# Cross attention: the softmax reciprocal taken of one column of each 32x32 block between two VectorE turns

### What is the reference?

```python
def _L0_xattn_ref(latents, context, cos, sin, ...):      # 16 heads of 64
    q = (lat @ Wq).reshape(b, n, HEADS, DHEAD).transpose(0, 2, 1, 3)
    k, v = jnp.split(ctx @ Wkv, 2, axis=-1)
    ...
    k = apply_rope(k, cos[None, None], sin[None, None])
    attn = jnp.einsum('bhnd,bhsd->bhns', q, k) * scale
    attn = jnp.clip(attn, -11.0, 11.0)
    attn = jax.nn.softmax(attn, axis=-1)
    out = jnp.einsum('bhns,bhsd->bhnd', attn, v)
    return out.transpose(0, 2, 1, 3).reshape(b, n, INNER) @ Wo + bo
```

### What was edited?

The reciprocal of 128x512 sums, in four instructions of 128x128, is replaced by three instructions. The first turns the whole bank (128x512) in 32x32 blocks from PSUM into `r`: since the 32 partitions of a block hold the same sums, all columns of a turned block are the same. The second takes the reciprocal of the first column of each of the 16 blocks in a row (128x16) into the new tile `rc`. The third turns `rc`, each value read 32 times, back into `r` (128x512). The first releases the PSUM bank. In the loop the three stand where the first three quarters stood, and the fourth place, after the addition (3, 0), holds none. The second waits on the first by the bank's semaphore, and the second and the third each end with a wait of VectorE on its own semaphore.

```diff
+        rc = sb("b_rc", [P, B // 32])
...
-                LINKS = 2 * CT + 2
+                LINKS = 2 * CT + 2 + 2 * (2 * PG)
...
-                            ins = dve.reciprocal(r[:, a * P:(a + 1) * P], bank(key)[:, a * P:(a + 1) * P])
-                            if a == 3:
-                                drain(key, ins)
+                                drain(key, dve.transpose(r[:, :], bank(key)))
+                            elif a == 1:
+                                wait_drained(dve, key, b)
+                                link(dve.reciprocal(rc[:, :], r[:, :].rearrange("p (n c) -> p n c", c=32)[:, :, 0]), b)
+                            elif a == 2:
+                                link(dve.transpose(r[:, :].rearrange("p (n c) -> p n c", c=32),
+                                                   rc[:, :].unsqueeze(2).broadcast_to([P, B // 32, 32])), b)
 
                         def o_scaled(p):
-                            wait_drained(dve, ("sum", g, p), b)
                             dve.wait_ge(ot_ready, b * (2 * PG) + (g * PG + p))
                             drain(("o", g, p), dve.tensor_tensor(o[:, :], bank(("o", g, p)), r[:, :], ALU.mult))
...
-                                    if p and at in ((1, 0), (2, 0), (2, 1), (3, 0)):
-                                        inverse(p - 1, ((1, 0), (2, 0), (2, 1), (3, 0)).index(at))
+                                    if p and at in ((1, 0), (2, 0), (2, 1)):
+                                        inverse(p - 1, ((1, 0), (2, 0), (2, 1)).index(at))
...
                         o_scaled(PG - 2)
-                        for a in range(4):
+                        for a in range(3):
                             inverse(PG - 1, a)
                             if a == 0:
                                 o_lo(PG - 2)
```

### What does the profiler show before the change?

How to read it: one execution, slowest core, us unless ns; L and a number is a source line. 1 busy time by engine, 2 the same in 40 slices (tenths; PEclk the granted TensorE clock), 3 DMA queues, 4 the chain that set the end, 5 groups by cost and what they waited for, 6 DMA issues and landing times. The chain is left out here.

```text
span 3086.7 us, 52104 instructions
## 1 busy us (share of the span) xinstructions
PE 2854.9 (92%) x17208; PEld 1957.5 (63%) x17256; DVE 2202.9 (71%) x3447; ACT 1436.9 (47%) x2079; POOL 1584.6 (51%) x1053
## 2 busy tenths in 40 slices
PE   8999999969999999999999999999999969899996
PEld 6888888853554554554554455455455359899996
DVE  4555555568778778778778777877877874588876
ACT  2223222244554554654554554554554532455555
POOL 3222222227547546546546655655645616577775
PEclk9999999979999999999999999999999989999998
DMA  9000000020010010010010010010010033487776
GB/s 264 17 16 15 16 15 16 15 65 11 11 43 11 15 39 11 15 42 8 15 43 8 14 43 8 14 43 7 14 46 8 11 106 141 144 221 217 218 214 187
DMA packets 145591, 182.42 MB, mean 59 GB/s; under 512 B 17040, under 2 KB 107408, under 8 KB 145296
## 3 DMA queue, kind: packets, MB, share of 16 engines
q1 hardware_dynamic: 120992, 149.51, 15.8%
q0 software_dynamic: 14304, 18.75, 3.7%
q10 hardware_dynamic: 10000, 10.38, 1.4%
HBM read 115.92 MB, written 45.90 MB: 52 GB/s over the span
## 5 line engine op out<-in xcount | busy, mean ns | idle before, releaser
L826 POOL TENSOR_SCALAR raw<-raw 128x1024 f32<-128x1024 f32 x416 | 684.6, 1646 | 189.7 <-ACT raw L1081 169.2
L1081 ACT ACTIVATE raw<-b_ps 128x1024 f32<-128x1024 f32 x416 | 410.7, 1021 | 362.1 <-PE b_ps L855 314.1
L968 PE MATMUL b_ps<-raw 128*64 128x512 f32 x1664 | 423.9, 612 | 57.1 <-POOL raw L826 57.1
L1232 DVE TENSOR_TENSOR b_acc<-b_acc,raw 128x1024 f32<-128x1024 f32 x304 | 399.3, 1314 | 89.8 <-POOL raw L826 80.3
L812 POOL TENSOR_TENSOR b_knat<-raw,b_knat 128x512 fp32r<-128x512 f32 x128 | 165.2, 1291 | 398.4 <-ACT b_knat L1035 398.4
L847 PE MATMUL b_ps<-b_QH,b_KT 128*128 128x512 f32 x1024 | 322.4, 427 | 14.1 <-ACT raw L1081 8.4
L847 PEld LDWEIGHTS b_ps<-b_QH,b_KT 128*128 128x128 f32 x1024 | 167.6, 188 | 242.0 <-issue 155.7
L1692 PE MATMUL c_ps<-c_xT_l,c_w_h 128*128 128x256 f32 x1504 | 307.7, 288 | 8.0 <-DVEq L1934 4.7
L968 PEld LDWEIGHTS b_ps<-raw 128*64 128x64 f32 x1664 | 95.6, 136 | 277.3 <-POOL raw L826 160.7
L1692 PEld LDWEIGHTS c_ps<-c_xT_l,c_w_h 128*128 128x128 f32 x1504 | 245.3, 193 | 14.2 <-DVEq L1934 7.4
L1205 DVE RECIPROCAL b_r<-b_ps 128x128 f32<-128x128 f32 x256 | 239.2, 945 | 16.4 <-PE b_ps L875 14.9
(11 more groups left out here) (262 smaller groups left out, 7070.2 us busy)
## 6 DMA issues: line engine op xcount, KB each, us to landing
c_raw<-in_L_ffn_W_dram SPq DMA_DIRECT2D x117, 512.0 KB, 6.3
b_QH<-b_QH SPq DMA_DIRECT2D x128, 128.0 KB, 2.4
xs<-zeros ACTq DMA_DIRECT2D x1, 10140.0 KB, 55.3
c_xg<-xs SPq DMA_DIRECT2D x39, 260.0 KB, 7.5
b_rows<-in_ctx_dram SPq DMA_DIRECT2D x9, 1024.0 KB, 7.8
a_xt<-in_x_dram SPq DMA_DIRECT2D x72, 64.0 KB, 2.2
b_rows<-x SPq DMA_DIRECT2D x9, 512.0 KB, 7.0
x<-a_x1t SPq DMA_DIRECT2D x64, 64.0 KB, 1.9
```

The costliest lines, as they stand in the source:

```text
L826: pool.tensor_scalar(pr, pr, HI, LO, ALU.min, ALU.max).then_inc(clipped, 1)
L968: mm = pe.matmul(bank(key)[hh * HD:(hh + 1) * HD, :], V[:, t, (2 * p + hh) * HD:(2 * p + hh + 1) * HD], place(unit(p, j, a))[:, hh * B:(hh ...
L1081: ins = act.activation(place(unit(p, j, a)), both(key), ACT.Exp, scale=SCALE)
L1232: dve.tensor_tensor(total, total, pr, ALU.add).then_inc(acc_ready, 1)
```

### How long did it take before?

| | |
|---|---|
| time, median of 3 runs | 3085.84 us (3078.64 to 3096.48) |
| profiled execution | 3086.7 us span, mean granted TensorE clock 0.981 of full |
| PE (TensorE matmul) busy | 2854.9 us, 92% |
| DVE (VectorE) busy | 2202.9 us, 71% |
| POOL (GpSimd) busy | 1584.6 us, 51% |
| ACT (ScalarE) busy | 1436.9 us, 47% |

### What happened to the run time?

Change in run time: +0.31%.

The changed kernel takes 3093.10 us (median of 20 runs, 3079.27 to 3112.25) against 3086.19 us (20 runs, 3073.15 to 3096.48): ratio 1.0031, 95% interval 1.0018 to 1.0044. By the ratio it is slower by 0.3% (the medians differ by 6.9 us), where 15 us less were forecast; the range ended at 3092.

A forecast was written before the change was run, and what follows sets the result against it. TensorE was taken to set the pace in cross attention, VectorE counting only where TensorE waits. Sooner additions at group ends (7 us) plus shorter clip waits (8 us) took 15 us off 3086: 3071 us, range 3048 to 3092.

The forecast's parts named there:

- 15 us less: Whole kernel: 7 us from sooner additions at group ends plus 8 us from clip waits, off 3086 us.
- TensorE sets the pace: Cross attention: VectorE counts only where TensorE waits, 57.1 us for clipped probabilities and 9.7 us of the ones-matmul.
- 0.45 to a change within 0.5%: Whole kernel: chance of a time within 0.5%, beside 0.45 for faster by over 0.5% and 0.10 for slower.
- an estimate of 1.6: VectorE, per pair in cross attention: the two turns and small reciprocal take about 1.6 us instead of 3.8.
- not 140: VectorE over 64 pairs: some 140 us saved, nearly all of it turning into VectorE idle time.
- with that reciprocal gone the addition starts about 0.46 us sooner: Group ends: without the fourth reciprocal the last addition and ones-matmul start sooner; 16 groups, 7 us, under the 9.7 us wait.
- where late additions hold back exponentials and so clips, I give 8 us: Cross attention: 8 us off the half of TensorE's 57.1 us clip waits that late additions cause.
- The rival named, 3104 us by clips that are held up: POOL clips stretched by turns or sooner additions: 64 pairs lose about 0.3 us each, 3104 us; slower given 0.10.

### Why was the prediction wrong?

**The main cause of the outcome.** 3071 us were forecast and 3093.1 measured, 0.3% more than before. In the profiled pair (one execution of each kernel) seven batches of the cross attention took 1598.6 us instead of 1591.0. That is not slower work: batches in which the granted TensorE clock stayed at 2.4 GHz (undisturbed ones) took 226.4 and 226.9 us against 226.5 to 226.8. It is the clock, which fell to 1.2 GHz for 3.4 us 11 times instead of 5. In both kernels batches with falls are longer by about 1 us per fall (227.5 with one and 228.4 with two in the kernel before, 228.8 with two and 230.0 with three in the changed one), and six more falls make up most of the 7.6 us. Why the changed kernel falls more often is not shown (see what stays open). The time outside these batches was as long in both (603.1 and 602.2 us behind the last one). All 16 falls stand at places where TensorE waits 0.4 to 1.1 us two to four times in succession for clipped probabilities and the running sum, or about 2 us (1.8 to 2.1) at the turn to a new batch. The Trainium skill, "TensorE: Matmul & The Clock Gate", "What's actually happening", says that the slow state is the default and that activity releases it; the traces agree in so far as none of the 16 falls stood elsewhere.

Two comparisons bear this out. With unused products put into those waits in both kernels, one fall was left in seven batches of each, and the batches took 1591.7 and 1593.9 us: of the 7.6 us between the kernels 2.2 were left. Over all runs of these two the medians were 3088.4 and 3089.6 us, but their ratios to the kernel before, 0.9992 and 1.0011, are uncertain by 0.0017 each, so this is support and no proof. And the clock goes with the time from run to run: the changed kernel had a mean clock of 0.978 against 0.981 for the kernel before, and of its 20 runs the six with 0.976 or less took 3094.7 to 3112.3 us, the four with 0.981 or more 3079.3 to 3088.9. Between kernels with different work it need not: those with the unused products had 0.984, the highest, and were not the fastest.

**What was right.** That TensorE sets the pace and that VectorE's time hardly counts: VectorE's busy time in the seven batches fell from 1253.8 to 1170.0 us, and undisturbed batches did not get shorter. The forecast also gave 0.45 to a change within 0.5%, and that is where the result lies. The price of the new work was right too, two turns of 0.71 us and a reciprocal of 0.25, 1.67 us a pair against an estimate of 1.6; VectorE as a whole saved 90 us (2202.9 to 2113.1) and not 140, partly by the correction below.

**The first step that failed: "with that reciprocal gone the addition starts about 0.46 us sooner", 7 us over 16 groups.** The addition that ends a group still started 0.46 us after the last clip (2474.16 to 2474.62). Ahead of it stands the correction, which subtracts one SBUF tile from another. Without the reciprocal it began while GpSimd still clipped, and took 1.52 us instead of 0.66, ending as long after the clip as before. Over all 64 its mean rose from 658 to 1098 ns, which also took back 28 us of what VectorE saved. Issuing the correction behind the addition, and nothing else, showed it: at a batch's end the addition then started 0.03 us after the clip and the ones-matmul (TensorE's sum over the partitions of a pair's finished running sum) waited 0.27 instead of 0.69 us. Undisturbed batches took 225.3 to 225.6 us instead of 226.4 and 226.9, about 1 us less each, 8 us over eight batches, and the kernel 3076.7 us. At the end of a batch's first group, though, the ones-matmul waited longer for the addition, 1.48 us instead of 0.69, and yet started 0.7 us sooner, since the waits for clips ahead of it shrank. So the gain of a batch is near the forecast's 0.9 us (twice 0.46), but only 0.42 us of it came by the way that was forecast. The reading error was to put the 0.46 us down to the reciprocal because it came first; the correction between it and the addition has two SBUF inputs and could not end before GpSimd was done. The Trainium skill, "SBUF — State Buffer", "SBUF: two separate sides", states it: a VectorE instruction with two SBUF inputs and a GpSimd one that reads SBUF lock each other out for the whole instruction. These traces agree: the correction that met a clip took up to 1.53 us instead of 0.65, and ended about 0.5 us after the clip.

**The second: "where late additions hold back exponentials and so clips, I give 8 us".** TensorE's wait for clips went from 57.1 to 55.6 us. ScalarE's waits for a tile that an addition still held did not shrink either, 57.6 us in all before and 64.7 after: an addition can't come before its clip, and VectorE's idle time ahead of the additions for clips grew instead (from 80.3 to 145.3 us in the largest group).

**The rival named, 3104 us by clips that are held up.** Its sign was there, its path was not: the clips took 829.6 instead of 821.7 us in all, but TensorE's waits for them did not grow and undisturbed batches were no longer. With both turns and the reciprocal left out the kernel was no faster (3101.2 us); that run had a new wait of 1.3 to 1.7 us in five batches and so does not isolate the new instructions' time.

**What the sum had no term for** is the clock. The kernel before already showed it: seven batches of the same work, 226.5 us to 228.4 us long, the longer ones at a clock of 0.99 and the shorter at 1.00. The kernels of this case had 1 to 15 falls in seven batches of one execution, at about 1 us each; a forecast of 15 us stood beside that without a word on it.

**What stays open.** Why the changed kernel had more falls on average. Its waits at the places in question are the same: 0.44, 1.08, 1.08 and 0.69 us at the end of a first group, where a fall stood in one of seven batches before and in four after. Moving the correction took the falls from 11 to 3 in the changed kernel, while the same move in the kernel before took them from 5 to 12 and cost 0.3%; of that one part is seen, a wait for the last addition that grew from 0.69 to 2.0 us at the end of each first group, with a fall at it in all seven batches. Putting VectorE's time back gave a ratio of 1.0007 (0.9989 to 1.0024) but 11 falls. Adding 0.2, 0.4 and 0.9 us of TensorE work per batch gave 6, 15 and 11 falls and times in the order of the work. So the number of falls can't be worked out from the schedule by what is known here, and each count is that of one execution. The stage behind the cross attention differs by chance as well: from the end of the last batch to the end of the kernel it took 587.8 to 608.3 us in the profiled executions, a spread wider than the 6.9 us between the two medians.

### What carries over to other kernels?

Before a wait is put down to the instruction that stands first in a queue, look at each one between it and the one that is late, and ask which of them would itself have waited. Where an engine's time is off the path, price its saving at zero until a row shows a wait that ends by it. In a kernel near TensorE's pace compare stretches at the same granted clock first; a difference of 0.3% can be the clock alone, and it may come from a change that does no more than shift when TensorE waits.

### What did the runs show of the hardware?

- TensorE's clock fell at short waits: at times at two of 1.08 us with 1.08 us of products between them, and at other times the same waits passed without a fall. At a wait of 2.0 us behind two of 0.7 and 0.9 it fell in all seven batches of one kernel. A fall lasted 3.4 us and cost its batch about 1 us.
- In one kernel the falls recurred at the same places of successive batches, 228.7 us apart, in five batches for one place and three for the other.
- A turn of 128x512 float32 in 32x32 blocks took 712 ns from PSUM, and 706 ns from SBUF with each input value read 32 times; a reciprocal 945 ns for 128 columns from PSUM and 246 ns for 16 strided columns from SBUF.
- A VectorE subtraction of two SBUF tiles took 0.65 us alone and up to 1.53 us when it met a GpSimd clip.
